# Expert passes in 40 one-tile groups, written out, and a threshold search with a one-pass float32r sum

## What was changed

`PAIR` becomes 1: 40 groups of one tile, and the shift that divides by the group's rows is 7 instead of 8. `experts_0` is written out without a loop. The gathered rows stay in eight buffers until the row is finished, so the copy `rest` is gone; the gather reads its indices from `source` directly, without the copy `ids` and the operation `spare`. The output rows have four buffers, as before, each of one tile.

```diff
-PAIR = 2
+PAIR = 1
...
-            then(dve.tensor_single_scalar(groups_i[:, :, :], groups_i[:, :, :], 8, ALU.arith_shift_right))
+            then(dve.tensor_single_scalar(groups_i[:, :, :], groups_i[:, :, :], 7, ALU.arith_shift_right))
...
-    G, F, RING = PAIR, H_0 // P, 4
+    G, F, ROW_RING, X_RING = PAIR, H_0 // P, 4, 8
...
-        ids, xg = ring("ids", [P, G], RING, U32), ring("xg", [P, G, IN_W], RING)
-        rest, row = ring("rest", [P, G, D], RING), ring("row", [P, G, OUT_W], RING)
+        xg, row = ring("xg", [P, G, IN_W], X_RING), ring("row", [P, G, OUT_W], ROW_RING)
...
-            with eng.Fori(1, GROUPS // RING) as r:
-                for p in range(RING):
-                    step(RING * r + p, p)
...
-                pool.tensor_copy(ids[p][:, :], source[:, i, bass.ds(G * n, G)]).then_inc(ids_ready, 1)
-                pool.wait_ge(ids_ready, n + 1)
-                pool.tensor_tensor(spare[:, p:p + 1], one[:, :], one[:, :], ALU.mult)
+            for n in range(GROUPS):
+                r = n % X_RING
+                if n >= X_RING:
+                    pool.wait_ge(row_ready, n - X_RING + 1)
                 for g in range(G):
...
+                    pool.indirect_dma_start(out=xg[r][:, g, :], out_offset=None, in_=table,
+                                            in_offset=bass.IndirectOffsetOnAxis(ap=source[:, i, k:k + 1], axis=0)).then_inc(gathered[r], 16)
...
+                if live(n):
+                    owner[n] = expert_of(pe, n)
+                    turn_rows(n)
+                if live(n - 1):
+                    first_layer(n - 1, owner[n - 1])
+                if live(n - 2):
+                    turn_hidden(n - 2)
+                if live(n - 3):
+                    second_layer(n - 3, owner[n - 3])
...
-                    act.copy(rest[p][:, :, :], xg[p][:, :, IN_W - D:]).then_inc(rest_ready, 1)
...
+                x_row, r = xg[m % X_RING], m % ROW_RING
...
+                if m >= ROW_RING:
+                    dve.wait_ge(sent[r], 16 * (m // ROW_RING))
```

In the threshold search the matrix `same` and the counts are float32r, the sum is two columns wide, and the fixed word and the alternative trial word are formed while TensorE sums:

```diff
-        zero, b1_rows = core.sb(st, "zero", [P, TILES, ACC_W]), core.sb(st, "b1_rows", [E_1 * FC, P])
+        zero, b1_rows = core.sb(st, "zero", [P, ACC_W]), core.sb(st, "b1_rows", [E_1 * FC, P])
...
-                    then(dve.tensor_scalar(junk[:, :], by_expert[:, :], trial[:, :].bitcast(F32), 0.0, ALU.is_ge, ALU.add, accum_out=count[:, :]))
+                    count_from(trial[:, :].bitcast(F32))
+                    if bit < BITS - 1:
+                        then(dve.tensor_tensor(fixed[:, :], fixed[:, :], flip[:, :], ALU.bitwise_xor))
                     if bit:
-                        then(dve.memset(bit_f[:, :], float(1 << (bit - 1))))
-                        then(dve.tensor_copy(bit_i[:, :], bit_f[:, :]))
+                        then(dve.tensor_single_scalar(other[:, :], fixed[:, :], 1 << (bit - 1), ALU.bitwise_xor))
                     dve.wait_ge(summed, BITS - bit + 1)
                     then(dve.tensor_scalar(flip[:, :], sum_ps[:, 0:1], float(CAP), float(1 << bit), ALU.is_ge, ALU.mult))
-                    then(dve.tensor_tensor(fixed[:, :], fixed[:, :], flip[:, :], ALU.bitwise_xor))
                     if bit:
-                        then(dve.tensor_tensor(trial[:, :], fixed[:, :], bit_i[:, :], ALU.bitwise_xor))
+                        then(dve.tensor_tensor(trial[:, :], other[:, :], flip[:, :], ALU.bitwise_xor))
...
-                    pe.wait_ge(did, START + STEPS * r + 1)
-                    pe.matmul(sum_ps[:, 0:1], same[:, :], count[:, :], start=True, stop=True).then_inc(summed, 1)
+                    pe.wait_ge(counted, r + 1)
+                    pe.matmul(sum_ps[:, 0:2], same_r[:, :], count[:, :], start=True, stop=True).then_inc(summed, 1)
```

More of the change, by code:

```diff
@@ L855, in experts_0 @@
         ring = lambda name, shape, k, dt=F32: [core.sb(st, f"{name}{j}", shape, dt) for j in range(k)]
-        ids, xg = ring("ids", [P, G], RING, U32), ring("xg", [P, G, IN_W], RING)
-        rest, row = ring("rest", [P, G, D], RING), ring("row", [P, G, OUT_W], RING)
+        xg, row = ring("xg", [P, G, IN_W], X_RING), ring("row", [P, G, OUT_W], ROW_RING)
         xgT, hs, hT, y = ring("xgT", [P, G, P], 2), ring("hs", [P, G, H_0], 2), ring("hT", [P, G, F, P], 2), ring("y", [P, G, D], 2)
-        one, spare = core.sb(st, "one", [P, 1]), core.sb(st, "spare", [P, RING])
@@ L860, in experts_0 @@
         bank = lambda name: [core.ps(st, f"{name}{j}", [P, 512]) for j in range(2)]
         x_ps, h_ps, t_ps, y_ps = bank("x_ps"), bank("h_ps"), bank("t_ps"), bank("y_ps")
-        names = ("one_ready", "ids_ready", "x_turned", "x_ready", "rest_ready", "h_done", "hs_ready", "h_turned", "hT_ready", "y_done", "y_ready", "row_ready")
-        (one_ready, ids_ready, x_turned, x_ready, rest_ready, h_done, hs_ready, h_turned, hT_ready, y_done, y_ready, row_ready) = (core.sem(n) for n in names)
-        gathered, sent = [core.sem(f"gathered{j}") for j in range(RING)], [core.sem(f"sent{j}") for j in range(RING)]
+        names = ("x_turned", "x_ready", "h_done", "hs_ready", "h_turned", "hT_ready", "y_done", "y_ready", "row_ready")
@@ L865, in experts_0 @@
+        (x_turned, x_ready, h_done, hs_ready, h_turned, hT_ready, y_done, y_ready, row_ready) = (core.sem(n) for n in names)
+        gathered, sent = [core.sem(f"gathered{j}") for j in range(X_RING)], [core.sem(f"sent{j}") for j in range(ROW_RING)]
         block = st.enter_context(nc.Block())
[L867 to L877, removed]
-            with eng.Fori(1, GROUPS // RING) as r:
-                for p in range(RING):
-                    step(RING * r + p, p)
-            for n in range(GROUPS, GROUPS + 3):
-                step(n, n % RING)
+        live = lambda m: 0 <= m < GROUPS
@@ L884, in expert_of @@
+        STEPS = GROUPS + 3
         def expert_of(eng, m):
-            return eng.value_load(expert[0:1, i, bass.ds(m, 1)], min_val=0, max_val=E_0 - 1)
+            return eng.value_load(expert[0:1, i, m:m + 1], min_val=0, max_val=E_0 - 1)
         @block.gpsimd
         def _(pool):
-            pool.memset(one[:, :], 1.0).then_inc(one_ready, 1)
-            pool.wait_ge(one_ready, 1)
             if i == 0:
                 pool.wait_ge(keep["x_out"], 64)
[L895 to L900, removed]
-                pool.tensor_copy(ids[p][:, :], source[:, i, bass.ds(G * n, G)]).then_inc(ids_ready, 1)
-                pool.wait_ge(ids_ready, n + 1)
-                pool.tensor_tensor(spare[:, p:p + 1], one[:, :], one[:, :], ALU.mult)
+            for n in range(GROUPS):
+                r = n % X_RING
+                if n >= X_RING:
+                    pool.wait_ge(row_ready, n - X_RING + 1)
@@ L904, in step @@
                 for g in range(G):
-                    pool.indirect_dma_start(out=xg[p][:, g, :], out_offset=None, in_=table,
-                                            in_offset=bass.IndirectOffsetOnAxis(ap=ids[p][:, g:g + 1], axis=0)).then_inc(gathered[p], 16)
-            run(pool, step)
+                    k = G * n + g
+                    pool.indirect_dma_start(out=xg[r][:, g, :], out_offset=None, in_=table,
+                                            in_offset=bass.IndirectOffsetOnAxis(ap=source[:, i, k:k + 1], axis=0)).then_inc(gathered[r], 16)
@@ L909, in _, with turn_rows, first_layer @@
         @block.tensor
         def _(pe):
+            def turn_rows(n):
+                pe.wait_ge(gathered[n % X_RING], 16 * G * (n // X_RING + 1))
+                if n >= 2:
+                    pe.wait_ge(x_ready, n - 1)
+                for g in range(G):
+                    mm = pe.transpose(x_ps[n % 2][:, g * P:(g + 1) * P], xg[n % X_RING][:, g, 0:D], ident[:, :])
+                mm.then_inc(x_turned, 1)
+            def first_layer(m, e):
+                pe.wait_ge(x_ready, m + 1)
+                if m >= 2:
+                    pe.wait_ge(hs_ready, m - 1)
+                for g in range(G):
+                    mm = pe.matmul(h_ps[m % 2][:, g * H_0:(g + 1) * H_0], xgT[m % 2][:, g, :], flat(w1[:, bass.ds(e, 1), :]), start=True, stop=True)
+                mm.then_inc(h_done, 1)
@@ new lines, in turn_hidden, with second_layer @@
+            def turn_hidden(m):
+                pe.wait_ge(hs_ready, m + 1)
+                if m >= 2:
+                    pe.wait_ge(hT_ready, m - 1)
+                for g in range(G):
+                    for f in range(F):
+                        k = F * g + f
+                        mm = pe.transpose(t_ps[m % 2][:, k * P:(k + 1) * P], hs[m % 2][:, g, f * P:(f + 1) * P], ident[:, :])
+                mm.then_inc(h_turned, 1)
+            def second_layer(m, e):
+                pe.wait_ge(hT_ready, m + 1)
+                if m >= 2:
+                    pe.wait_ge(y_ready, m - 1)
+                for g in range(G):
+                    for f in range(F):
+                        mm = pe.matmul(y_ps[m % 2][:, g * D:(g + 1) * D], hT[m % 2][:, g, f, :], w2[:, bass.ds(F * e + f, 1), :].rearrange("p a d -> p (a d)"),
```

(116 more changed lines are left out.)

## The program it belongs to

```python
# first layer: 8 experts, hidden width 256, the two best for each token, one after the other
for i in range(2):
    eo = _selected_expert(boost, topk_idx[:, :, i], W1, b1, W2, b2)   # relu(x W1 + b1) W2 + b2
    outs.append(eo)
    if i < 1:
        boost = boost + 0.5 * eo
fused = sum(topk_vals[:, :, i:i + 1] * outs[i] for i in range(2))
return _layer_norm(residual + fused, ln_gamma, ln_beta)

# second layer: 16 experts, hidden width 512, each takes its `top_k` = 256 best tokens
_, idx = jax.lax.top_k(logits.T, top_k)
xe = xn[idx]
...
```

## Where the time went without the edit

| what | value |
|---|---|
| time of the profiled execution, its span | 2452.34 us, 2450.6 us |
| mean granted clock of TensorE | 0.907 |
| busy: TensorE, VectorE, ScalarE, GpSimd | 1949.8, 1671.6, 1207.2, 630.2 us |
| `h_ps` matmuls of both passes (L929), busy | 58.3 us, 192 of 430 ns |
| `y_ps` matmuls (L949), busy | 56.9 us, 384 of 295 ns |
| `t_ps` and `x_ps` transposes (L939, L920), busy | 31.3 us, 21.5 us |
| bias add `hs` (L985), 128x512 | 33.2 us, 48 of 692 ns |
| gathers of the first pass (L905) | 47.8 us, 48 of 995 ns |
| `in_tile` (L820), `what` (L767), 128x1536, two of each | 3038 ns, 3487 ns each |

### One profiled run, no edit

How to read it: one execution, slowest core, us unless ns; L and a number is a source line. 1 busy time by engine, 2 the same in 40 slices (tenths; PEclk the granted TensorE clock), 3 DMA queues, 4 the chain that set the end, 5 groups by cost and what they waited for, 6 DMA issues and landing times. The chain is left out here.

```text
span 2450.6 us, 36377 instructions
## 1 busy us (share of the span) xinstructions
PE 1949.8 (80%) x11676; PEld 1502.2 (61%) x11677; DVE 1671.6 (68%) x3967; ACT 1207.2 (49%) x2698; POOL 630.2 (26%) x743
## 2 busy tenths in 40 slices
PE   6999999999999999974678223899989998832771
PEld 4777777777777777754556222677667766722661
DVE  5888888888888888865344578677567755557533
ACT  5777777777777777760223232333223322240432
POOL 0111111111111111111646526344124411000382
PEclk9999999999999999986889766899999999965896
DMA  6000000000000000020244200000000000030243
GB/s 201 1 1 1 1 1 1 1 1 1 1 1 1 1 1 1 1 89 9 73 101 106 54 30 0 1 0 0 1 1 0 0 1 3 2 101 30 71 95 82
DMA packets 62637, 65.37 MB, mean 27 GB/s; under 512 B 6304, under 2 KB 51824, under 8 KB 62240
## 3 DMA queue, kind: packets, MB, share of 16 engines
q1 hardware_dynamic: 51472, 45.36, 6.0%
q0 software_dynamic: 11024, 18.23, 4.2%
HBM read 42.93 MB, written 20.38 MB: 26 GB/s over the span
## 5 line engine op out<-in xcount | busy, mean ns | idle before, releaser
L445 ACT ACTIVATE prob<-prob,negmax 128x512 f32<-128x512 f32 x512 | 371.2, 725 | 61.7 <-DVE negmax L512 57.7
L517 DVE TENSOR_TENSOR probT<-turn_ps,probT 128x512 fp32r<-128x512 f32 x512 | 346.6, 688 | 80.4 <-ACT probT L435 71.1
L278 POOL TENSOR_TENSOR x<-x,scaled 128x512 f32<-128x512 f32 x128 | 165.1, 1290 | 897.4 <-DVE scaled L529 897.4
L435 ACT CAST probT<-turn_ps 128x512 fp32r<-128x512 f32 x512 | 297.3, 581 | 126.8 <-PE turn_ps L333 126.8
L512 DVE CUSTOM_DVE_ANT_0 prob<-score_ps,bias 128x512 f32<-128x512 f32 x512 | 332.4, 687 | 1.8 <-issue 1.8
L333 PE MATMUL turn_ps<-ident,prob 128*128 128x128 f32 x2048 | 290.5, 279 | 39.0 <-DVE probT L517 34.5
L333 PEld LDWEIGHTS turn_ps<-ident,prob 128*128 128x128 f32 x2048 | 223.1, 140 | 137.1 <-DVE probT L517 101.6
L345 PE MATMUL ctx_ps<-probT,val 128*128 128x512 f32 x1024 | 270.1, 405 | 0.0
L323 PE MATMUL score_ps<-k,q 64*128 64x512 f32 x1536 | 247.9, 427 | 5.1 <-DVE negmax L512 3.7
L345 PEld LDWEIGHTS ctx_ps<-probT,val 128*128 128x128 f32 x1024 | 178.0, 188 | 61.5 <-issue 23.0
L323 PEld LDWEIGHTS score_ps<-k,q 64*128 64x128 f32 x1536 | 124.8, 185 | 81.8 <-issue 35.1
(11 more groups left out here) (497 smaller groups left out, 4097.3 us busy)
## 6 DMA issues: line engine op xcount, KB each, us to landing
ew<-L_ffn_fc_weight SPq DMA_DIRECT2D x32, 256.0 KB
bias<-bias_line SPq DMA_DIRECT2D x16, 448.0 KB, 10.1
mid_rows<-row SPq DMA_DIRECT2D x24, 256.0 KB
last_rows<-row SPq DMA_DIRECT2D x24, 128.0 KB
rows_dram<-rows SPq DMA_DIRECT2D x1, 2304.0 KB, 9.6
acc_dram<-zero POOLq DMA_DIRECT2D x1, 2112.0 KB, 16.4
acc<-acc_dram SPq DMA_DIRECT2D x4, 528.0 KB, 6.7
x_rows<-x SPq DMA_DIRECT2D x4, 512.0 KB, 5.9
```

The costliest lines, as they stand in the source:

```text
L278: pool.tensor_tensor(mine, mine, scaled[a][:, :, :], ALU.add).then_inc(added, 1)
L435: act.copy(probT[0][:, g % QT, :], turn_ps[g % 2][:, :]).then_inc(turned_hi, 1)
L445: act.activation(prob[p][a][:, i, :], prob[p][a][:, i, :], ACT.Exp, bias=negmax[p][:, i, a:a + 1], scale=-1.0, accum_out=total[p][:, i, a: ...
L517: dve.tensor_tensor(probT[1][:, g % QT, :], turn_ps[g % 2][:, :], probT[0][:, g % QT, :].bitcast(F32), ALU.subtract).then_inc(turned_lo, 1)
```

## On the chip

The kernel now needs 2.4% less time.

The changed kernel takes 2402.17 us (median; 2398.8 to 2403.16) against 2459.05 us for the kernel before in the same comparison: a ratio of 0.976, 95% interval 0.9732 to 0.9787, so about 57 us less. The profiled execution took 2398.8 us with a span of 2397.1 us, 53.5 us under the span before. The forecast was 2413 us with a range of 2398 to 2432 us: the direction and the range held, and so did the term of the threshold search; those of the passes and of the places did not.

A forecast was written before the change was run, and what follows sets the result against it. The prediction took TensorE's work to set the passes' pace. From 2458 us it subtracted 30 for the passes, 2 for the places and 13 for the search: 2413 us, 2398 to 2432 in 8 of 10 cases.

The forecast's parts named there:

- the term of the threshold search: Threshold search: fixed word's update runs under the sum, one float32 pass instead of two; 31 x 0.42 = 13 us less.
- the passes: Two passes of the first experts: each saves 8 us of steps and 7 us of fill, together 30 us.
- the places: Building the places ahead of the passes: 40 wide instead of 48, some 2 us less.
- TensorE's work sets the pace: Passes before the change: stores at 1.75 us a tile, TensorE busy 17.07 of 20 us, VectorE 11.14.
- A step of 1.85 us, because one tile has the same handovers as two: Passes: 39 one-tile steps at 1.85 us take 72 us where 23 groups took 80, 8 us less a pass.
- A fill of 14 us: Start of each pass, before its first store: 20.7 us shortens to about 14, each of four steps handling one tile.
- The copies don't set the pace: Passes: the copies on ScalarE and GpSimd do not set the pace; no saving counted for them.
- Four row buffers might hold a step at 2.1 us; loads of instructions, handovers or store waits at 2.9 us: Passes: 2.1 us steps as high end; 2.9 us steps would make the time 2495 us; chance of slower 0.03.

## Afterwards

### Why the prediction was right in total and wrong in two of its three terms

The kernel took 2402.2 us where 2413 was forecast, inside the range of 2398 to 2432 us and near its low end. Most of the gain is in the two passes of the first experts, which shrank from 204.8 to 154.0 us. Three pieces add up to these 50.8 us. With the loop written out and nothing else changed, the passes took 191.7 us, 13.1 less. With groups of one tile, the other edits and still 48 tiles they took 184.4 us, 7.3 less again. With 40 tiles in place of 48 they took 154.0 us, and this piece, 30.4 us, is the largest: fewer tiles are the main cause of the gain.

Groups of one tile pay only with a further edit that the prediction passed over. The weights of a matmul are addressed by the expert's number, which TensorE loads at run time. Before, it was loaded right ahead of each of the two layers; now it is loaded once a step and used one and three steps later. With the two late loads put back on TensorE alone the kernel took 2444.4 us, 42 us more, and the passes 197.7 us. Groups of one tile that were written out, with 40 tiles and the old loads, took 200.9 us in the passes, more than the 191.7 us of groups of two.

- **"TensorE's work sets the pace"**: half right. TensorE was busy 17.07 of 20 us, but the 1.73 to 1.75 us a tile were not its work alone. In the same trace a step of two tiles took 2.42 us (1.21 us a tile), while about one step in four took 4.3 us or more, one of them 6.12 us with TensorE idle up to 1.46 us at a time. Part of the long steps were the turns of the hardware loop: written out and nothing else, the old kernel took 2443.5 us against 2460.2, and a group of two tiles 3.18 us instead of 3.46. Long steps of near 5 us remained there; what holds them is open.
- **A step of 1.85 us, because one tile has the same handovers as two**: this step of the prediction failed. It measured 1.64 us on average, and a step without a gap 1.52 us. A tile in a group of its own does cost more than one of a pair (1.52 us against 1.21 in steps without a gap), more even than the 0.1 us that was allowed; but the 1.75 us it was added to already held the long steps, most of which went. In two passes the steps saved 32 us where 16 were forecast. What would have undone this were the late loads, two in each step however small: with one-tile groups and the old loads a step took 2.34 us in the trace, with a gap of 0.51 us ahead of the first layer. So the change to one tile alone, in its old loop, took 2489.0 us and was slower than before; written out as well, 2462.1 us and no gain. With one early load instead, and nothing else new, the same kernel took 2417.6 us.
- **A fill of 14 us**: it was 10.9 us in the first pass (1187.4 - 1176.5) against 19.7 before, both from the first gather, and 12.5 us from the last store of the first pass to the first of the second, against 22.0. The reason given, that each step of the fill handles one tile, fits; the two fills saved 18 us where 14 were forecast.
- **"The copies don't set the pace"**: right. With the old copies of rows and indices and four gather buffers kept, the passes took 154.6 us, without them 154.0.
- **Two microseconds from building the places 40 wide**: wrong in sign. The first gather came 7.1 us later than before. VectorE's wide operations did get shorter (the first `in_tile` 1.49 us instead of 1.76), which brought TensorE's 128 matmuls of this part about 1.0 us forward, and the attention part happened to end 2.6 us earlier in this execution. But these matmuls took 29.0 us from the first start to the last instead of 18.2, as they ran at half clock (below).
- **13 us from the search**: right. It took 54.7 us instead of 67.4, a step 1.68 us instead of 2.09. The one pass saved 0.21 us of it and the moved update 0.2 us.
- **Four row buffers might hold a step at 2.1 us; loads of instructions, handovers or store waits at 2.9 us**: neither came. In the changed kernel no engine's wait for a store shows between 1200 and 1240 us, and TensorE's waits are 1.8 us in all. Two steps there took 2.4 us, each with a packet of the instruction queue q8 in the same 3 us, the only two of that queue from 1200 to 1236 us; whether fetching instructions held them was not tried.

In the sum: the passes gave 50.8 us where 30 was forecast, the places took 7.1 where 2 were to be gained, the search gave 12.7 where 13 was forecast. 50.8 - 7.1 + 12.7 = 56.4, less 2.9 us of small shifts in untouched stretches, is the 53.5 us between the two spans. That the total came within 11 us is in part luck, as the error of the places took back 9 of the 21 us by which the passes were missed. The low end of the range, with steps of 1.65 us and a fill of 12 us, was near to what happened in the passes.

The Trainium skill, in Advanced Engine Details and Errata, section Sequencer Loop, says that an engine's sequencer reads instructions and pushes those of the engine into a queue, that it starts to execute control instructions itself, in ucode, and that "other engine instructions can be read & queued while ucode executes". If the load of the number counts among these, the changed kernel's trace agrees: the load of the expert's number ran from 1222.0 to 1222.6 us while matmuls that do not need it ran from 1221.99 to 1222.82 us. Right ahead of its use the same load, 0.30 us and 0.17 us of register work after it, left TensorE's matmuls idle for 0.54 us a step over 18 steps. The early load may not be quite free either: in the changed kernel TensorE's matmuls are idle 1.2 us in 24 steps ahead of the turn of the rows, which follows it in the program.

With groups of two tiles the early load was never tried. In the trace before, 96 late loads were there too, and the step of 2.42 us shows no gap for them, while some others show gaps of 0.20 to 0.54 us ahead of the first or the second layer. How much they made up of the old 1.73 us a tile is open, and so is whether 24 written-out groups of two with early loads would come near to the changed kernel.

### What to carry to other kernels

When an engine's matmuls are addressed by a value that is loaded at run time, load it one step ahead and keep it, and count such loads per step: with half the work in a step their share doubles. A wait marked "issue" ahead of the same line in every step was, here, the engine's own load; the view by source line shows such instructions, which do not count as busy. A named releaser in such a place can be a coincidence, so check which tile the released instruction really needs. Before a pace is taken as an engine's work, list the single steps: an average of 1.73 us a tile hid steps of 2.4 us for two tiles and steps of more than 6 us. And before making groups smaller, try the smaller group with everything else old: here that kernel was 29 us slower, and it took the loop written out and the moved load to turn it into a gain.

### What the runs showed of the hardware

The load of a number from SBUF into a register of TensorE's queue took 0.30 us (median of 160), the register work behind it 0.15 and 0.02 us. A turn of the hardware loop, with four groups in it and five engines taking part, cost about 1.3 us with groups of two tiles and 1.4 us with groups of one; how much of that is the clock is not told apart.

Building the places, TensorE does 128 matmuls with the same weights' shape in a row, 96 columns wide before and 80 after. The rows by tile, first of the kernel before, with 96 columns:

```profile
L781 PE MATMUL back_ps<-what,in_lane x128: 275/275/498, 1148.9 to 1167.1; 128*128 128x96 f32 x128
```

and of the changed kernel, with 80:

```profile
L781 PE MATMUL back_ps<-what,in_lane x128: 421/421/474, 1145.3 to 1174.3; 128*128 128x80 f32 x128
```

The narrower ones took longer, 421 ns against 275, because they ran at the lower of TensorE's two levels (1.2 GHz). The windows of the kernel before (engines busy, then the granted clock):

```profile
1130.00:1149.00 19.00, 0.13 (x1) 0.16 (x1) 18.38 (x21) 0.00 (x0) 4.21 (x1) 0.56 0.00 0
1149.00:1168.00 19.00, 16.47 (x128) 16.17 (x128) 9.90 (x12) 0.00 (x0) 2.77 (x1) 0.90 0.00 1
```

and of the changed kernel:

```profile
1126.00:1145.00 19.00, 0.96 (x2) 0.00 (x0) 17.32 (x21) 0.00 (x0) 3.38 (x1) 0.50 0.00 0
1145.00:1175.00 30.00, 27.83 (x128) 27.46 (x128) 10.05 (x11) 0.00 (x0) 2.47 (x2) 0.50 0.00 1
```

In both TensorE had next to nothing to do for the 19 us ahead (0.13 and 0.96 us busy). The clock then rose in the kernel before (0.90 over the stretch) and stayed at 0.50 through the changed one's. It was the same in every trace taken: in the three kernels with 96 columns (before, written out with pairs, and the changed one with 48 tiles) the median matmul took 275 ns, in the five with 80 columns 421 ns. From the first start to the last the 128 took 18.2, 21.0 and 21.7 us with 96 columns and about 29 us with 80, so the clock cost the changed kernel 7 to 11 us ahead of its passes. Why it stayed low no run here shows.

The Trainium skill, in TensorE: Matmul & The Clock Gate, section What's actually happening, says that "the default state is throttled, and activity releases the throttle". The rows of the kernel before agree, with 0.56 over the stretch of one matmul and 0.90 over the next. Those of the changed kernel do not: TensorE was busy 27.83 of 30 us and stayed at 0.50, and here the measurement decides.
